# Attention, experts and combination as one program block, with the next slot's rows transposed beside h

## The chip, the cores and the metric

The kernel runs on one core of a Trainium2 chip. The metric is the device time of one execution in microseconds. A run of the kernel before was timed three times; beside these times there is one profiled execution with its trace.

## The reference

One layer with attention and a mixture of experts side by side, all in float32. 4096 tokens (2 batches of 2048) of width 512.

```python
xn = _layernorm(x, axis=-1)
x = x + attention(xn) + ffn(xn)
# attention: 16 query heads of 32, 2 key/value heads, causal
attn = softmax(where(causal, -inf, Q @ K.T / sqrt(32)))
out = (attn @ V) @ Wo + bo
# ffn: 8 experts, width 352, each token goes to its best 2; and one shared expert, width 704
scores = softmax(x @ gate_w)
topk_w, topk_idx = top_k(scores, 2)
g = silu(x @ w_gate[e]) * (x @ w_up[e])
routed = sum over the chosen e of topk_w * (g @ w_down[e])
shared = (silu(x @ sw_gate) * (x @ sw_up)) @ sw_down
out = routed + shared
```

## The kernel before

The program is four blocks, one after the other. A block gives each engine its own list of instructions; engines wait for each other by semaphores, and between blocks all engines meet at a barrier. A matrix product takes its operands as two parts (float32r), `_h` and `_l`, and sums three products: high by high, high by low, low by high. ScalarE (ACT) makes the high part by a copy, VectorE (DVE) the low part by a subtraction.

**Projections** (lines up to 812). Layernorm, queries, keys, values, gate, the shared expert, in 8 batches of 512 tokens. Normalised rows go to `xn_scratch`, queries and keys to scratches in HBM, x + bias + shared expert to `y_scratch`. DVE works out for each token the two slots that it takes.

**Attention** (lines 815 to 1377). 8 units (4 query heads each) of 4 query blocks of 512; a block has 4, 8, 12 or 16 steps of 128 keys. The last unit runs its blocks from the longest to the shortest. Before a block's scores, its row maxima are needed: PE makes scores for them in *pieces* (`piece`, into `p_prep`), DVE takes the maxima, `fin` transposes them and SP copies them by DMA into two extra rows of the queries (`set_max`), beside two rows of ones in the keys. The order is made by a planner: `ATOMS` lists all pieces, `FIRST` of them run ahead of the first scores, and `spread_over_steps` deals the rest to the steps by estimated times. In a step PE makes scores of the next step, ACT the exponentials, PE weighs the values; GpSimd (POOL) adds exponentials for the sums and, in the first 256 steps, issues the 64 scatters that fill the slot table in HBM. `sums` adds up on PE, `invert` on DVE, `weigh_out` on POOL divides, `store_o` on SP stores.

**Experts** (lines 1379 to 1631). Every expert's tokens are rounded up to tiles of 128: 71 slots. `gather` on POOL loads the rows of a slot into one of two buffers `xg`, `transpose_x` on PE transposes them, ACT and DVE split them (`xT_hi`, `xT_lo`) as they split the expert's weights (`weights_gu` in four chunks, `weights_dn` in three). Then PE makes gate and up, ACT silu, DVE h, PE transposes h, and one slot later PE multiplies by the down weights; ACT scales the result (`ye`) and POOL scatters it to `y_scratch` with an add (`give`), each scatter after the landing of the one before. SP loads the eight experts' weights, two under way at a time. The order in PE's list for slot t:

```python
transposes of h (slot t - 1)
gate and up (slot t)
transpose_x(t + 1, 1 - k)
down (slot t - 1)
```

**Combination** (lines 1634 to 1728). Wo is loaded and split; for each of 32 tiles of tokens, SP loads the attention's output (`at`) and `y_in`, ACT and DVE split `at` (`upper`, `lower`), PE multiplies by Wo into one of two PSUM banks, DVE adds y (`acc`), ACT stores.

## Time and profile before

| what | us |
|---|---|
| median of 3 runs (2323.24 to 2328.13) | 2323.5 |
| the profiled execution | 2324.7 |
| its span, first to last instruction | 2323.0 |
| PE busy | 2180.0 (94%) |
| DVE busy | 1474.7 (63%) |
| ACT busy | 1244.0 (54%) |
| POOL busy | 1106.5 (48%) |
| last instruction of the projections starts | 552.5 |
| first of attention starts | 556.2 |
| last of attention starts | 1697.8 |
| first of the experts starts | 1704.7 |
| last of the experts starts | 2212.1 |
| first of the combination starts | 2221.5 |

The span runs from the first to the last instruction; the execution's own time is 1.7 us longer, and 1.2 us above the median. Busy shares are averages over four stages that are bound in different ways, so the sections below read each stage by itself. A matmul's duration in the trace includes its way through the array: the time between the starts of two matmuls is what PE spends on one.

### The profile page before, as it was taken

What the parts mean: (1) busy time and instruction counts of PE and PEld (TensorE: products, weight loads), DVE (VectorE), ACT (ScalarE), POOL (GpSimd) and SP (SyncE); (2) the same over time, 40 slices, a digit from 0 to 9 for tenths busy, and PEclk for the clock granted to TensorE, in tenths of its full rate; (3) what the DMA queues carried; (4) which work ended last, traced back from release to release, by engine and by line L of the source; (5) the groups of instructions that cost most, each with busy time, mean ns of one, the idle gap of its engine ahead of it and who ended that gap; (6) DMA issues with size and microseconds to landing.
All of it is one profiled execution on the core that took longest, in us unless ns stands there. A gap on an engine that the chain in (4) does not pass through costs nothing. (4 is left out here: it accounts for less than half of the span.)

```text
span 2323.0 us, 37451 instructions
## 1 busy us (share of the span) xinstructions
PE 2180.0 (94%) x12572; PEld 1538.1 (66%) x12572; DVE 1474.7 (63%) x2790; ACT 1244.0 (54%) x2341; POOL 1106.5 (48%) x489
## 2 busy tenths in 40 slices
PE   5999999996999999999999999999968999999969
PEld 4787777775555555555555545555447999999857
DVE  4333333335777666676666666765348999999934
ACT  3222221221256565555656556566648999999812
POOL 2211111111157586686848758589714445445400
PEclk9999999997699999999999999999989999999979
DMA  7322333232401102101120110000066444444478
GB/s 217 105 95 92 104 105 105 84 116 65 86 20 38 38 20 55 34 19 38 29 60 20 38 36 22 11 8 9 11 226 176 79 79 76 80 79 74 72 204 258
DMA packets 117630, 178.91 MB, mean 77 GB/s; under 512 B 22880, under 2 KB 47456, under 8 KB 117120
## 3 DMA queue, kind: packets, MB, share of 16 engines
q1 hardware_dynamic: 94448, 130.61, 19.7%
q0 software_dynamic: 18448, 38.24, 9.3%
q10 hardware_dynamic: 4608, 8.39, 0.9%
q8 instruction: 78, 1.28, 0.2%
q14 instruction: 48, 0.39, 0.1%
HBM read 104.95 MB, written 71.70 MB: 76 GB/s over the span
## 5 line engine op out<-in xcount | busy, mean ns | idle before, releaser
L1134 POOL TENSOR_TENSOR prob_sum<-prob_sum,probs 128x2048 f32<-128x2048 f32 x144 | 660.9, 4590 | 338.3 <-ACT probs L1179 326.7
L1179 ACT ACTIVATE probs<-p_sc 128x512 f32<-128x512 f32 (+3 forms) x1184 | 565.9, 531 | 462.1 <-PE p_sc L1321 246.9
L1213 DVE TENSOR_REDUCE chunk_max<-p_prep 128x1 f32<-128x1024 f32 x256 | 304.7, 1216 | 86.0 <-PE p_prep L1298 85.6
L1216 DVE CUSTOM_DVE_ANT_0 masked_scores<-p_prep,masked_tail 128x640 f32<-128x640 f32 (+3 forms) x256 | 253.3, 1019 | 103.8 <-PE p_prep L1298 103.5
L1336 PE MATMUL p_o<-probs,v_all 128*32 128x512 f32 (+3 forms) x2368 | 278.4, 542 | 0.4 <-ACT probs L1179 0.4
L1469 POOL DMA_INDIRECT y_scratch<-ye,slot_token_and_weight x71 | 138.2, 1946 | 239.5 <-ACT ye L1537 239.5
L1554 DVE TENSOR_TENSOR gu_lr<-w_gu,gu_hr 128x704 fp32r<-128x704 f32 x284 | 239.7, 885 | 12.2 <-ACT gu_hr L1502 7.2
L1321 PE MATMUL p_sc<-q_rest,k_early 98*128 98x512 f32 (+3 forms) x608 | 224.8, 403 | 0.0
L1321 PE MATMUL p_sc<-q_rest,k_other 98*128 98x512 f32 (+3 forms) x608 | 220.8, 404 | 1.6 <-ACT probs L1179 0.9
L1298 PE MATMUL p_prep<-k_early,q_rest 96*128 96x512 f32 (+2 forms) x608 | 195.2, 406 | 20.7 <-DVE chunk_max L1213 11.1
L1502 ACT ACTIVATE gu_hr<-w_gu 128x704 fp32r x284 | 208.2, 784 | 7.7 <-issue 3.4
L1298 PE MATMUL p_prep<-k_other,q_rest 96*128 96x512 f32 (+2 forms) x608 | 181.3, 379 | 18.3 <-DVE chunk_max L1213 10.3
L363 POOL TENSOR_TENSOR hT_l<-hf,hT_h 128x512 fp32r<-128x512 f32 x40 | 51.9, 1298 | 300.8 <-ACT hT_h L424 300.8
L1321 PEld LDWEIGHTS p_sc<-q_rest,k_other 98*128 98x128 f32 x608 | 107.9, 189 | 127.4 <-ACT probs L1179 101.0
L1321 PEld LDWEIGHTS p_sc<-q_rest,k_early 98*128 98x128 f32 x608 | 109.5, 190 | 122.2 <-ACT probs L1179 95.5
L1223 DVE CUSTOM_DVE_ANT_0 masked_scores<-p_prep,masked_tail 128x128 f32<-128x128 f32 (+3 forms) x256 | 114.1, 486 | 65.9 <-PE p_prep L1298 65.7
L722 PE MATMUL p_out<-xT_h,gu_h 128*128 128x512 f32 x352 | 141.6, 402 | 7.6 <-ACT act_g L417 7.5
L1298 PEld LDWEIGHTS p_prep<-k_early,q_rest 96*128 96x128 f32 x608 | 109.7, 203 | 57.5 <-DVE chunk_max L1213 21.7
L722 PE MATMUL p_out<-xT_l,gu_h 128*128 128x512 f32 x352 | 140.2, 398 | 0.0
L722 PE MATMUL p_out<-xT_h,gu_l 128*128 128x512 f32 x352 | 140.2, 398 | 0.0
L1298 PEld LDWEIGHTS p_prep<-k_other,q_rest 96*128 96x128 f32 x608 | 105.0, 190 | 45.8 <-DVE chunk_max L1213 16.3
L1563 DVE TENSOR_TENSOR dn_lr<-w_dn,dn_hr 128x512 fp32r<-128x512 f32 (+1 forms) x213 | 133.9, 683 | 1.9 <-ACT dn_hr L1510 1.9
(214 smaller groups left out, 4322.4 us busy)
## 6 DMA issues: line engine op xcount, KB each, us to landing
q_rest<-q_columns_scratch SPq DMA_DIRECT2D x84, 256.0 KB, 4.6
xs<-in_L_attn_x SPq DMA_DIRECT2D x8, 1024.0 KB, 7.9
xn_scratch<-xn SPq DMA_DIRECT2D x8, 1024.0 KB, 5.5
q_columns_scratch<-qT_h SPq DMA_DIRECT2D x32, 256.0 KB, 2.0
q_columns_scratch<-qT_l SPq DMA_DIRECT2D x32, 256.0 KB, 2.0
xr<-in_L_attn_x SPq DMA_DIRECT2D x32, 256.0 KB, 2.9
y_scratch<-y_sb SPq DMA_DIRECT2D x32, 256.0 KB, 2.0
attention_scratch<-o_sb SPq DMA_DIRECT2D x32, 256.0 KB, 4.9
```

The costliest lines, as they stand in the source:

```text
L722: ins = pe.matmul(dst, w_(c), x_[:, c, :], start=(c == 0 and j == 0), stop=(c == DK - 1 and j == 2))
L1134: pool.tensor_tensor(prob_sum[:, b % 2], prob_sum[:, b % 2], probs_of(g), ALU.add).then_inc(added, 1)
L1179: act.activation(probs_of(g)[:, h_, q0:QB], p_sc[:, n % SC_BANKS, q0:QB], ACT.Exp, scale=SCALE).then_inc(exp_done, 1)
L1213: dve.tensor_reduce(chunk_max[:, b % 2, at:at + 1], bank, AX.X, ALU.max).then_inc(x_read, 1)
L1216: dve.tensor_tensor_reduce(out=masked_scores[:, n % 2, 0:cols], in0=bank[:, 0:cols], in1=mask[:, 2 * QB - cols:2 * QB], scale=1.0, scalar= ...
L1298: return pe.matmul(bank[:, at:at + cols], q_[0:KROWS, h_, t * P:(t + 1) * P], k_[0:KROWS, k0:k0 + cols], start=True, stop=True)
L1321: ins = pe.matmul(bank[:, q0:QB], keys(u)[:, kt * P:(kt + 1) * P], queries(block_of(g))[:, h_, q0:QB], start=True, stop=full(g))
L1336: ins = pe.matmul(p_o[h_ * DH:(h_ + 1) * DH, q0:QB], v_, probs_of(g)[:, h_, q0:QB], start=(kt == 0), stop=end_of_block(g))
L1469: pool.indirect_dma_start(y_d, bass.IndirectOffsetOnAxis(slot[:, t, 0:1], 0), ye[:, t % 2], None, compute_op=ALU.add).then_inc(y_stored, 16)
L1502: act.activation(gu_h[:, c], w_gu[:, bass.ds(e, 1), c].rearrange("p a b n -> p (a b) n"), ACT.Copy).then_inc(gu_hi, 1)
L1554: dve.tensor_tensor(gu_l[:, c], w_gu[:, bass.ds(e, 1), c].rearrange("p a b n -> p (a b) n"), gu_h[:, c], ALU.subtract).then_inc(gu_lo, 1)
L1563: dve.tensor_tensor(dn_l[0:r, c, :], w_dn[0:r, bass.ds(e, 1), c, :].rearrange("p a n -> p (a n)"), dn_h[0:r, c, :], ALU.subtract).then_inc ...
```

## The change

The three blocks after the projections become one, without barriers between them. Their tiles share SBUF and PSUM by opening and closing one layer of allocations after the other, and semaphores guard every reuse. Nine things change besides:

- The ones in the keys: POOL sets those of `k_early` in batch 2 of the projections and those of `k_other` at attention's start (two `memset` of 2 x 2048, on DVE before).
- `FIRST` is eight pieces longer: eight of the sixteen pieces of the second block run ahead of the first scores. The planner then deals 6, 5 and 3 atoms to the first three steps instead of 10, 7 and 5, and the same as before to all others.
- Expert 0 is loaded when the last unit of attention begins, expert 1 when the last sums are made, ahead of the last two stores of attention on SP.
- The slot table is loaded, and slots 0 and 1 gathered, in the last unit, on POOL. Slot 0 is transposed on PE ahead of attention's last sums.
- In a slot the transposes of x (slot t + 1) follow those of h (slot t - 1), ahead of gate and up; `p_x` has two banks, and gathers are issued a slot earlier.
- ACT waits for all of attention's stores ahead of slot 0's down weights (`dn_h` lies where they were read from).
- Wo is loaded behind the last expert and split in the last two slots; the first four tiles of `at` are loaded when the last gate/up product is done, and the first is split ahead of the last `ye` on ACT.
- The first y may be loaded when the last scatter has landed; SP waits for that, not a barrier.
- The combination has six PSUM banks instead of two.

The core of the diff:

```diff
+                    if i == 2:
+                        pool.wait_ge(xr_ready, TB * i)
+                        pool.memset(k_early[KROWS:QROWS].bitcast(F32), 1.0).then_inc(k_early_ones, 1)
+                        pool.wait_ge(k_early_ones, 1)
...
-            FIRST = len(pieces_of(0))
+            FIRST = len(pieces_of(0)) + 8
...
+                        if b == LAST_UNIT:
+                            sp.wait_ge(sc_done, HG * block_start(b))
+                            load_expert(sp, 0)
+                sp.wait_ge(x_made, TURN[("sums", len(BLOCKS) - 1)] + 1)
+                load_expert(sp, 1)
                 store_o(len(BLOCKS) - 2)
                 store_o(len(BLOCKS) - 1)
-                for s in o_stored:
-                    sp.wait_ge(s, 16 * len(BLOCKS) // 2)
...
+                    if g == block_start(LAST_UNIT) + 6:
+                        pool.wait_ge(slots_loaded, 16)
+                        gather(pool, 0)
+                        gather(pool, 1)
                 weigh_out(len(BLOCKS) - 1)
...
-                dve.memset(k_early[KROWS:QROWS].bitcast(F32), 1.0).then_inc(ones_set, 1)
-                dve.memset(k_other[KROWS:QROWS].bitcast(F32), 1.0).then_inc(ones_set, 1)
...
+                            if a == len(BLOCKS) - 1:
+                                transpose_x(pe, 0, 0)
                             sums(a)
...
+            def transpose_x(pe, t, k):
+
+                pe.wait_ge(gathered[k], 16 * (t // 2 + 1))
+                wait(pe, xTl_done, t - 1)
+                for c in range(DK):
+                    ins = pe.transpose(p_xs[k][:, c, :], xg[:, k, c * P:(c + 1) * P], ident[:])
+                ins.then_inc(xT_done, 1)
...
+                gather(pool, 2)
+                gather(pool, 3)
                 for t in range(SLOT_TILES):
-                    if t + 3 < SLOT_TILES:
-                        gather(t + 3)
+                    if t + 4 < SLOT_TILES:
+                        gather(pool, t + 4)
                     give(t)
-                pool.wait_ge(y_stored, 16 * SLOT_TILES)
...
+                    if isinstance(t, int) and t == 0:
+                        for s in o_stored:
+                            act.wait_ge(s, 16 * len(BLOCKS) // 2)
...
+                    if here and not after:
+                        wo_upper(act, 0)
+                        wo_upper(act, 1)
...
+                    if before and not here:
+                        wo_upper(act, 2)
+                        wo_upper(act, 3)
+                        upper(act, 0)
...
                         ins.then_inc(hT_done, 1)
+                    if after:
+                        transpose_x(pe, t + 1, 1 - k)
                     if here:
...
                             ins.then_inc(gu_used, 1)
-                    if after:
-                        transpose_x(t + 1, 1 - k)
                     if before:
...
+            IN_RING, BANKS = 4, 6
...
+            def combine_sync(sp):
+                for s in o_stored:
+                    sp.wait_ge(s, 16 * len(BLOCKS) // 2)
+                sp.wait_ge(gu_used, DK * SLOT_TILES)
+                for t in range(IN_RING):
+                    load_at(sp, t)
+                sp.wait_ge(dn_lo, HC * SLOT_TILES)
+                sp.wait_ge(y_stored, 16 * SLOT_TILES)
                 for t in range(TILES):
...
+                wo_lower(dve, 2)
+                wo_lower(dve, 3)
+                lower(0)
                 for t in range(TILES):
                     if t + 1 < TILES:
                         lower(t + 1)
```

PE in the loop over slots, before: from the last matmul of gate and up (`p_ur`) to the first of down (`p_yr`). `p_xr` holds the transposed rows of x.

```order
L1614 MATMUL p_ur<-gu_hr,xT_lr 128x352
L1593 ISA
L1596 MATMUL p_xr<-ident,xg 128x128 [waits xTl_done_r,gathered1]
L1596 MATMUL p_xr<-ident,xg 128x128 x3
L1622 REGISTER_ALU [waits hTl_done_r]
L1625 ISA [waits y_out_r]
L1627 MATMUL p_yr<-dn_hr,hT_hr 128x512 [waits dn_lo]
```

And now, from the transposes of h (`p_hTr`), which follow the last matmul of down, to the first matmul of gate and up:

```order
L1632 MATMUL p_hTr<-ident,h_r 128x128 [waits h_done_r]
L1632 MATMUL p_hTr<-ident,h_r 128x128 x2
L1483 ISA
L1486 MATMUL p_xr<-ident,xg 128x128 [waits xTl_done_r,gathered0]
L1486 MATMUL p_xr<-ident,xg 128x128 x3
L1639 ISA [waits xTl_done_r]
L1642 MATMUL p_gr<-gu_hr,xT_hr 128x352 [waits gu_lo]
```

The four transposes of x have left the place between up and down and stand behind those of h.

SP at the end of attention, before: the last stores, the barrier and the load of expert 0.

```order
L1093 DMA attention_scratch<-o_sb 128x512 [waits o_ready] x3
L815 UNCONDITIONAL_BRANCH [waits o_stored1,o_stored0]
L1441 UNCONDITIONAL_BRANCH [waits barrier_Pool_Activation_PE_DVE_SP_release]
L1448 DMA w_gu<-in_L_ffn_w_gate 128x4x352
L1450 DMA w_gu<-in_L_ffn_w_up 128x4x352
L1452 DMA w_dn<-in_L_ffn_w_down 128x2x512
L1454 DMA w_dn<-in_L_ffn_w_down 96x512
```

And now, from the third last store on; the first load is that of expert 1, the second that of expert 2:

```order
L1104 DMA attention_scratch<-o_sb 128x512 [waits o_ready]
L1462 DMA weights<-in_L_ffn_w_gate 128x4x352 [waits x_made]
L1464 DMA weights<-in_L_ffn_w_up 128x4x352
L1466 DMA weights<-in_L_ffn_w_down 128x2x512
L1468 DMA weights<-in_L_ffn_w_down 96x512
L1104 DMA attention_scratch<-o_sb 128x512 [waits o_ready] x2
L1462 DMA weights<-in_L_ffn_w_gate 128x4x352 [waits w_loaded_even]
```

The last two stores stand behind a whole expert's load, and no barrier is left.

ACT from the last two slots into the combination, before: `ye` are the slots' outputs, `hT_hr` the upper part of the last slot's h.

```order
L1537 ACTIVATE ye<-p_yr,slot_token_and_weight 128x512 [waits y_stored_r,y_done_r]
L1520 ACTIVATE hT_hr<-p_hTr 128x384 [waits hT_done_r]
L1537 ACTIVATE ye<-p_yr,slot_token_and_weight 128x512 [waits y_stored_r,y_done_r]
L1379 UNCONDITIONAL_BRANCH
L1705 UNCONDITIONAL_BRANCH [waits barrier_Pool_Activation_PE_DVE_SP_release]
L1718 ACTIVATE wo_h<-wo 128x512 [waits wo_loaded]
L1710 ACTIVATE at_h<-at 128x512 [waits at_loaded0]
```

And now:

```order
L1577 ACTIVATE ye<-p_yr,slot_token_and_weight 128x512 [waits y_stored_r,y_done_r]
L1553 ACTIVATE hT_hr<-p_hTr 128x384 [waits hT_done_r]
L1680 ACTIVATE wo_h<-wo 128x512 [waits wo_loaded] x2
L1691 ACTIVATE at_h<-at 128x512 [waits dn_lo,at_loaded0]
L1577 ACTIVATE ye<-p_yr,slot_token_and_weight 128x512 [waits y_stored_r,y_done_r]
L1691 ACTIVATE at_h<-at 128x512 [waits at_loaded1]
L1691 ACTIVATE at_h<-at 128x512 [waits a_done,at_loaded2]
```

Two parts of Wo and the first tile of `at` are split ahead of the last `ye`; the second tile of `at` comes behind it.

## Rows read from the trace of the kernel before

**Rows 1.** Stretches, core 0: start:end, length, busy (instructions) of five engines, clock, DMA share, GB/s

```profile
1960.00:2204.00 244.00, 243.88 (x1449) 226.24 (x1447) 237.17 (x361) 228.47 (x396) 119.66 (x72) 1.00 0.45 77
...
2230.00:2232.00 2.00, 2.00 (x5) 1.59 (x6) 2.00 (x4) 1.07 (x3) 0.00 (x0) 0.50 1.13 335
```

**Rows 2.** Timeline, start of attention: start, duration, engine, line, operation, tiles, count, [idle before]

```profile
557.25 0.29 POOL L1122 TENSOR_SCALAR_AFFINE_SELECT masked_tail<-masked_tail 128x128 f32<-128x128 f32 x1
...
560.75 2.45 PE L1298 MATMUL p_prep<-k_early,q_early 96*128 96x128 f32 x6 [8.27 <-DVE ones_v L1269]
...
561.70 0.29 DVE L1223 CUSTOM_DVE_ANT_0 masked_scores<-p_prep,masked_tail 128x128 f32<-128x128 f32 x1 [1.00 <-PE p_prep L1298]
...
577.95 0.79 PE L1321 MATMUL p_sc<-q_early,k_early 98*128 98x512 f32 x1 [8.51 <-DMA q_early<-max_T]
...
581.44 0.82 DVE L1216 CUSTOM_DVE_ANT_0 masked_scores<-p_prep,masked_tail 128x640 f32<-128x640 f32 x1 [9.71 <-PE p_prep L1298]
...
590.64 0.82 DVE L1216 CUSTOM_DVE_ANT_0 masked_scores<-p_prep,masked_tail 128x640 f32<-128x640 f32 x1
```

**Rows 3.** Timeline, from the last sums of attention to the experts' first slot

```profile
1695.80 0.72 DVE L1258 STREAM_TRANSPOSE sum_T<-p_prep 128x512 f32<-128x512 f32 x1 [5.67 <-PE p_prep L1350]
...
1696.84 0.71 DVE L1264 STREAM_TRANSPOSE inv_sum<-inv_T 128x512 f32<-128x512 f32 x1
...
1704.69 0.39 SPq L1448 DMA_DIRECT2D w_gu<-in_L_ffn_w_gate  x1
...
1716.03 3.30 DVE L1554 TENSOR_TENSOR gu_lr<-w_gu,gu_hr 128x704 fp32r<-128x704 f32 x4 [0.99 <-ACT gu_hr L1502]
...
1717.07 0.63 PE L1614 MATMUL p_gr<-gu_hr,xT_hr 128*128 128x352 f32 x1 [3.47 <-DVE gu_lr L1554]
...
1723.83 0.55 PE L1606 MATMUL p_hTr<-ident,h_r 128*128 128x128 f32 x3 [0.95 <-DVE h_r L1581]
```

**Rows 4.** Timeline, from the last slot's output to the combination's third tile

```profile
2211.17 0.69 ACT L1537 ACTIVATE ye<-p_yr,slot_token_and_weight 128x512 f32<-128x512 f32 x1 [4.88 <-DMA y_scratch<-ye,slot_token_and_weight]
...
2212.14 1.55 POOL L1469 DMA_INDIRECT y_scratch<-ye,slot_token_and_weight  x1 [4.38 <-ACT ye L1537]
...
2229.77 0.79 PE L1680 MATMUL p_a<-wo_h,at_h 128*128 128x512 f32 x1 [19.50 <-DVE at_l L1688]
...
2237.92 0.39 PE L1680 MATMUL p_a<-wo_h,at_h 128*128 128x512 f32 x1
```

**Rows 5.** Timeline of POOL, scatters under the loads: the first and the fourth of four

```profile
1733.76 2.27 POOL L1469 DMA_INDIRECT y_scratch<-ye,slot_token_and_weight  x1 [9.67 <-ACT ye L1537]
...
1763.32 1.56 POOL L1469 DMA_INDIRECT y_scratch<-ye,slot_token_and_weight  x1 [6.15 <-ACT ye L1537]
```

**Rows 6.** Timeline, one steady slot of the experts: PE and DVE

```profile
1952.73 0.60 PE L1596 MATMUL p_xr<-ident,xg 128*128 128x128 f32 x4
...
1953.09 0.48 PE L1627 MATMUL p_yr<-dn_hr,hT_hr 128*128 128x512 f32 x1
...
1954.08 0.52 DVE L1581 TENSOR_TENSOR h_r<-p_ur,act_gr 128x352 f32<-128x352 f32 x1
...
1955.27 0.49 PE L1606 MATMUL p_hTr<-ident,h_r 128*128 128x128 f32 x3
...
1959.42 0.60 PE L1596 MATMUL p_xr<-ident,xg 128*128 128x128 f32 x4
```

**Rows 7.** Timeline of SP, weight loads: the first issue for expert 2 and for expert 3

```profile
1714.84 0.37 SPq L1448 DMA_DIRECT2D w_gu<-in_L_ffn_w_gate  x1
...
1722.11 0.37 SPq L1448 DMA_DIRECT2D w_gu<-in_L_ffn_w_gate  x1
```

**Rows 8.** DMA issues, 2211 to 2230 us: tiles, queue, operation, count, KB each, median us to landing

```profile
wo<-in_L_attn_Wo SPq DMA_DIRECT2D x4, 256.0 KB, 3.5
...
y_in<-y_scratch SPq DMA_DIRECT2D x4, 256.0 KB, 6.0
...
y_scratch<-ye,slot_token_and_weight POOLq DMA_INDIRECT x1, 4.9
```

More of the change, by code:

```diff
@@ L982, in spread_over_steps @@
                 lead = 6.0
-                points = [(0.0, ends[0])]
+                points = [(0.0, sum(vector_time(a) for a in ATOMS[:FIRST]))]
                 for b in range(1, len(BLOCKS)):
@@ L992, in spread_over_steps @@
                     hull.append(pt)
-                beside, n, given = [], FIRST, ends[0]
+                beside, n, given = [], FIRST, sum(vector_time(a) for a in ATOMS[:FIRST])
                 for g in range(NG):
@@ L1193, in _, with attention_vector @@
                 take_out(len(BLOCKS) - 1)
-            @block.vector
-            def _(dve):
+            def attention_vector(dve):
                 def piece(a):
@@ L1581, in body @@
                         dve.tensor_tensor(h[:, 0:H], p_u[:, 0:H], act_g[:], ALU.mult).then_inc(h_done, 1)
+                    if here and not after:
+                        wo_lower(dve, 0)
+                        wo_lower(dve, 1)
                     if after:
-                        xT_lo(t + 1)
+                        xT_lo(dve, t + 1, 1 - k)
                         weights_gu(t + 1, e, REST)
@@ L1588, in _, with experts_tensor @@
                 both_slots(dve, body)
[L1590 to L1599 removed]
+            def experts_tensor(pe):
                 def body(t, k):
```

294 lines of the change are left out of this document (152 added, 142 removed).

## The prediction

> **What bounds the kernel now.** I read the busy tenths over the span first. They show a PE that is busy nearly everywhere and four stages: projections to 552 us, attention from 556 us, experts from 1705 us, combination from 2221 us. Then I read the stretches: in the steady slots of the experts PE is busy 243.88 of 244 us, DVE 237.17, ACT 228.47 [rows 1]; so PE sets a slot's time there, and DVE and ACT follow closely. What is not bound by PE is the seams between stages, so I read the timeline around each seam. The reader should see three holes.
>
> At the start of attention PE gets its first matmul at 560.75 us because it waits for memsets on DVE, and DVE stands idle 9.71 us after the first maxima, while these go through a DMA to the queries: the first scores come at 577.95 us, the next piece at 581.44 us [rows 2]. At the hand-over to the experts DVE ends attention at 1697.55 us, the weight loads are issued at 1704.69 us, and the first gate/up matmul starts at 1717.07 us [rows 3]. At the end ACT waits 4.88 us for an earlier scatter before it writes the last slot's rows, POOL scatters them at 2212.14 us, and the first matmul of the combination starts at 2229.77 us, 19.50 us idle behind it [rows 4]. In between nothing changes its order except the place of the transposes within a slot.
>
> **The sum.** All terms are on the time axis of the profiled execution (2324.7 us, 1.7 us more than its span; 1.2 us above the median of the runs shown).
>
> *Start of attention, 11 us gained.* The ones in the keys are set by POOL in an earlier stage (early keys) or beside the first pieces (other keys), so PE need not wait for DVE. The mask is the next limit: POOL ends it at 557.54 us, so DVE's first piece comes at some 557.7 us and not 561.70 us: 4.0 us [rows 2]. Then eight pieces of the second block stand ahead of the first scores. They took DVE 581.44 to 590.64 us, 9.2 us, and now fit in the 9.71 us hole [rows 2]. If DVE paced all of the first block, 4.0 + 9.2 = 13.2 us would be gained; if PE paced it, the gain is that of the first scores plus PE's share of eight pieces. The first scores cannot start before 577.95 - 4.0 us (the maxima's DMA) nor before PE has made the eighth piece, which needs DVE's sixth: about 1.5 us later. That gives 2.5 us and, with 0.7 us of PE for each of eight pieces (an estimate from 2.45 us for the first six matmuls, two to a piece [rows 2]), 5.6 us: 8.1 us. I take 11: DVE had the longer waits there, but PE was not far behind. The ends 8 and 13 stay for the range. POOL's two memsets cost nothing: no work of POOL is due at either place; if that cover went, a memset would cost 2 us once, half of the 4.0 that the two and the ones took on DVE's path.
>
> *Hand-over to the experts, 19 us gained, 2 given back.* Without the barrier nothing of slot 0 waits for a load issued at 1704.69 us: expert 0 comes a unit earlier, the slot table and two gathers in the last unit (three more instructions on POOL; they stand between adds whose results are needed several steps later, so 0; at most 1.56 us, what a scatter takes of POOL [rows 5], for each). PE's four transposes of slot 0 go ahead of the last sums and push them by 0.36 us [rows 6]. So DVE ends attention at 1697.9 us; the first low part takes 0.83 us (3.30 us for four [rows 3]); the first gate/up matmul starts at 1698.7 us instead of 1717.07 us: 18.3 us. Slot 0 then took 6.76 us to the transposes of h at 1723.83 us [rows 3], with slow first matmuls (0.63 us); PE idles only 3 us now, so I add 0.7: 19, ends 18.3 and 20.
>
> Against this stands the new wait of ACT for the last two stores of attention, ahead of slot 0's down weights, with h, ye and all later slots queued behind it on ACT. On SP's queue these stores now follow the load of expert 1. That load is issued when the last sums are made, at 1695.80 + 0.36 us [rows 3, 6], and loads come through at 7.27 us each, seen when SP is released for the next two [rows 7]; with some 2 us of latency it ends at 1705.4 us, the stores about 1.5 us later, 1707 us. ACT wants the down weights about when h of slot 0 is turned, 6.8 us after the first gate/up matmul, at 1705 us. If the stores overtake the load, nothing is lost; if they wait, 2 us. I take 2, since the two releases lie one load apart, as loads served one behind the other would have them. The page "DMA: Bandwidth & Descriptors" of the Trainium skill (section on queues, rings and completion order) says that on each DMA engine descriptors are consumed in ring order, though completion is not first in, first out for an issuing engine; by its first half the sum holds the 2 us, by the second alone it would be 2 us better, and the releases in these rows agree with the first.
>
> *First slots under the weight loads, 2 us lost.* While the loads run, the scatters pace the slots: POOL's scatters start at 1733.76 us and, three later, at 1763.32 us, 9.85 us apart, against a slot of 6.69 us [rows 5, 6]. Each scatter waits for the landing of the one before it, and ACT's ye too. That chain stays. The loads end about 12 us earlier than before, but the slots start 17 to 19 us earlier, so some 6 us more of the slots lie under loads: 6 x 3.16/9.85 = 2 us. Ends: 0, if gathers a slot ahead free as much, and 6.3, two more slow slots. One expert is in use for several slots, so no later slot waits for weights.
>
> *Steady slots, 0.* Per slot the same 7 transposes, 24 and 9 matmuls remain; only the order changes. The 4 transposes of x take 0.36 us before the first down matmul, and the stretch from there to h's transposes holds just 9 matmuls [rows 6]: I see no gap that joining them would close. Gathers get a slot of lead more, but in the steady stretch PE had 0.12 us of idle in all [rows 1], so there is nothing to win.
>
> *Hand-over to the combination, 12.8 us gained.* Wo's split moves into ACT's and DVE's waits in the last two slots, among them the 4.88 us [rows 4]; the first tiles of attention are loaded when gate/up ends. PE can do tiles 0 and 1 at once. Then a new wait decides: DVE adds tile 0 before it splits tile 2, and that add needs y, which SP may load only after the last scatter. The scatter starts at 2212.14 us and lands 4.9 us later [rows 4, 8]; y takes between 3.5 us (Wo's load, first in an empty queue) and 6.0 us (y beside other loads) [rows 8]. I take 4.0, near the empty queue: 2221.0 us. An add and a split of 128x512 on DVE (0.71 us for one of that size [rows 3]) put tile 2 at 2222.4 us, against 2237.92 us: 15.5 us. The six banks don't help past this. PE has then stood some 6 us; at 2230 us, after its stand, the granted clock was 0.50 (1.2 GHz) [rows 1], and two tiles took 8.15 us against at most 5.7 us later (30 tiles to the end of the span at 2323.0 us): 2.7 us to pay again. 15.5 - 2.7 = 12.8; ends 10.8 (y in 6.0 us) and 16 (3.5 us, clock kept). From tile 2 on PE sets the pace as before.
>
> Sum: 11 + 19 - 2 - 2 + 12.8 = 38.8, say 39 us: 2285.7 us for an execution like the profiled one, 2284.5 us as the median.
>
> **Rivals.** (1) *The slots become slower, and the kernel with them.* Now h's transposes stand at PE's head right behind the down matmuls, and those of x and gate/up behind them. Today the x transposes fill 0.36 us there. h was ready at 1954.60 us; PE will ask for it at 1955.27 - 0.36 = 1954.91 us [rows 6], a margin of 0.3 us. If DVE comes later than that, each 0.1 us costs 7 us over 70 slots. The kernel is slower than before when h is 0.3 + 0.56 us late (39 us lost); at 0.3 + 0.7 it takes 2333 us. For it: DVE is busy 97% [rows 1], and on PE's queue a late h stops data that are ready. Against it: down ends earlier, so ACT and DVE start earlier too, and PE is what they wait for now. The page "TensorE: Matmul & The Clock Gate" (Part 2) of the Trainium skill says that matmuls stay in program order and only weight loads are pulled ahead; by it PE could not slip the x transposes past a late h, and no row here shows such a case. (2) *The slots slip a little*, 0.1 to 0.3 us past the margin: 7 to 21 us lost, 2291 to 2306 us. (3) *The seams pay less*: the start is paced by PE (8), the combination by y (10.8), and ACT's and POOL's new waits stop the hand-over for 10 us: 2297 to 2315 us. That the change does not do what it says, an empty hole that stays, belongs here. (4) *The seams pay more*: PE's clock returns earlier in the first block, since PE is fuller there, and the gathers' lead removes slow slots: 2262 to 2272 us. For it: half clock at the seams [rows 1]; against it: the pieces still wait for DVE.
>
> **How the numbers follow.** The forecast 0.74 (its ends, terms not all bad at once: 2273 to 2297 us), rival 1 0.05, rival 2 0.09, rival 3 0.06, rival 4 0.06. The range 2271 to 2299 us holds the forecast, half of rival 2 and a little of 3 and 4: 8 in 10. About 0.2%, 4.6 us, is what a measurement of this kernel can tell from no change; 2318.9 us is the edge. Faster: all but rival 1 and the worst of 2 and 3 together, 0.92; the same 0.03; slower 0.05.
>
> **What would show it.** The first piece on DVE about 5 us after the projections' last add and eight pieces before the first scores; PE's first gate/up matmul within 4 us of the last sums; ACT waiting about 2 us for attention's stores ahead of slot 0's down weights; 6.7 us between h's transposes in the steady slots, with PE never idle; four or so slow slots; two tiles of the combination, then PE idle for y, then no more. I am wrong if the steady slot is over 6.8 us, if PE waits for h in most slots, or if a seam keeps its old length.

## The result, and the profile after

The changed kernel took 2287.73 us (median of 4 runs, 2284.31 to 2289.0) against 2323.4 us, 35.7 us less. The ratio taken over the single runs is 0.9839 (95% interval 0.9822 to 0.9856); the two medians alone give 0.9846. The forecast was 2284.5 us with a range of 2271 to 2299 us, so the time lies inside it, 3.2 us above the forecast. The profiled execution took 2289.0 us with a span of 2287.3 us, 35.7 us shorter than the span of before. Laid side by side, the two traces give for each seam:

| term | forecast | profiled |
|---|---|---|
| projections (last add of y at 552.52 us before, 554.16 us now) | none | -1.6 |
| start of attention (to the sums of the second block) | +11 | +12.1 |
| last unit of attention | 0 (-0.4 counted in the next term) | -6.0 |
| last sums to the first scatter of the experts (37.96 us before, 21.29 us now) | +19 - 2 | +16.7 |
| first scatter to the ninth (63.01, 65.90) | -2 | -2.9 |
| ninth scatter to the last (415.37, 413.17) | 0 | +2.2 |
| last scatter to the end of the span (110.86, 95.63) | +12.8 | +15.2 |
| sum | +38.8 | +35.7 |

A seam is the stretch from the end of one stage to the full pace of the next. The projections were hardly edited. In the executions profiled for this document with the same code there, that last add came between 552.05 and 554.32 us, so 1.6 us are no more than the variation from one execution to the next.

**Start of attention.** The timeline of the changed kernel at the places of [rows 2]:

```profile
559.21 0.29 DVE L1241 CUSTOM_DVE_ANT_0 masked_scores<-p_prep,masked_tail 128x128 f32<-128x128 f32 x1 [1.27 <-POOL masked_tail L1135]
...
576.49 0.63 PE L1340 MATMUL p_sc<-q_early,k_early 98*128 98x512 f32 x1
...
600.87 0.50 PE L1340 MATMUL p_sc<-q_rest,k_early 98*128 98x512 f32 x1 [2.51 <-DMA q_rest<-max_T]
```

The first piece comes 5.05 us behind the projections' last add, 9.18 us before: the 4.1 us from the mask and the ones are there. The first scores come 22.33 us behind it (25.43 before), with the eight pieces ahead of them. A new wait appears: PE stands 2.51 us for the second block's maxima. PE's clock is seen in the stretches, first of the kernel before, then of the changed one (start:end, length, busy time and count of PE, its weight loads, DVE, ACT and POOL, granted clock as a share of 2.4 GHz, DMA share, GB/s):

```profile
560.00:589.00 29.00, 16.79 (x44) 11.65 (x44) 14.81 (x52) 3.37 (x6) 0.00 (x0) 0.50 0.56 114
...
589.00:624.00 35.00, 34.23 (x109) 20.08 (x111) 26.02 (x51) 8.40 (x18) 0.00 (x0) 0.50 0.44 92
```

```profile
560.00:589.00 29.00, 24.59 (x67) 16.11 (x68) 20.50 (x61) 4.35 (x8) 2.12 (x2) 0.50 0.72 147
...
589.00:600.00 11.00, 8.19 (x49) 5.17 (x47) 10.27 (x22) 2.64 (x8) 0.00 (x0) 0.99 0.91 195
...
603.00:610.00 7.00, 6.85 (x23) 4.44 (x23) 5.30 (x12) 3.16 (x6) 0.00 (x0) 0.52 0.00 0
...
640.00:650.00 10.00, 10.00 (x71) 4.65 (x74) 3.98 (x5) 3.47 (x6) 0.00 (x0) 0.66 0.06 22
```

Before, PE had 0.50 of its clock (1.2 GHz) until 624 us; it was busy 16.79 of 29 us first. Now it is busy 24.59 us in the same stretch, and has the full clock from 589 us, but for two falls: it is at half clock from 603 to 610 us, after PE had been busy 9.85 of the 14 us from 589 us on, and again for some 7 us between 640 and 650 us, after it had been busy 8.98 of the 10 us ahead. The sums of the first block come 15.2 us earlier (59.27 us behind the projections' last add, 74.47 before), those of the second 12.1 us.

How much of this gain is left goes with the clock. Ten profiled executions have this start: the change's own and those of experiments 1 to 3 and 7 to 12 below. Over the 62 us from 36 us behind the last add on, the mean granted clock was 0.92 in five of them, and the second block's sums came 13.1 to 13.8 us earlier than before the change; it was 0.89 in four, with 11.5 to 12.1 us, and 0.86 in one, with 10.2 us. In the kernel before it was 0.71.

**Last unit of attention.** This is where the forecast missed. POOL before, and PE's sums of the last unit's first block:

```profile
1591.31 28.24 POOL L1134 TENSOR_TENSOR prob_sum<-prob_sum,probs 128x2048 f32<-128x2048 f32 x6
...
1629.01 1.07 PE L1356 MATMUL p_prep<-prob_sum,ones_v 128*32 128x512 f32 x8 [2.96 <-POOL prob_sum L1134]
```

And in the changed kernel, with the load of the slot table and the two gathers:

```profile
1579.59 0.60 POOL L1174 DMA_DIRECT2D slot_token_and_weight<-slot_scratch  x1
...
1581.46 18.79 POOL L1150 TENSOR_TENSOR prob_sum<-prob_sum,probs 128x2048 f32<-128x2048 f32 x4
...
1600.41 1.01 POOL L1473 DMA_INDIRECT xg<-xn_scratch,slot_token_and_weight  x1 [0.16 <-POOL prob_sum L1150]
...
1601.72 0.97 POOL L1473 DMA_INDIRECT xg<-xn_scratch,slot_token_and_weight  x1 [0.30 <-issue]
...
1602.71 18.68 POOL L1150 TENSOR_TENSOR prob_sum<-prob_sum,probs 128x2048 f32<-128x2048 f32 x4
...
1621.44 1.94 PE L1377 MATMUL p_prep<-prob_sum,ones_v 128*32 128x512 f32 x8 [5.39 <-POOL prob_sum L1150]
```

Before, POOL made eight additions without a gap (37.65 us; the line above shows six of them), and PE stood 2.96 us for the last of them. Now three DMA issues stand in that row. They take 0.60, 1.01 and 0.97 us with small gaps; the row starts 0.6 us later and takes 39.9 us from its first to its last addition instead of 37.65. PE stands 5.39 us. During that stand its clock falls: the granted clock is 0.50 from 1621.4 to 1623.4 us, where it was 1.00 after the stand of 2.96 us before the change, and the next eight matmuls take 1.94 us instead of 1.07. The sums of this block come 54.21 us behind those of the block before (50.45 us before the change): 3.8 us. Those of the next block lose 1.5 us more, and the last sums 0.7 us, with the transposes of slot 0 ahead of them (forecast 0.4).

**Hand-over to the experts**, at the places of [rows 3]:

```profile
1691.31 0.72 DVE L1276 STREAM_TRANSPOSE sum_T<-p_prep 128x512 f32<-128x512 f32 x1 [1.00 <-PE p_prep L1371]
...
1695.34 0.63 PE L1642 MATMUL p_gr<-gu_hr,xT_hr 128*128 128x352 f32 x1 [3.52 <-DVE gu_lr L1587]
...
1702.27 0.55 PE L1632 MATMUL p_hTr<-ident,h_r 128*128 128x128 f32 x3 [1.39 <-DVE h_r L1614]
...
1704.37 1.68 ACT L1543 ACTIVATE dn_hr<-weights 128x512 fp32r x3 [0.87 <-DMA attention_scratch<-o_sb]
```

From the last sums to the first matmul it is 4.03 us, 21.27 us before: 17.2 us. Forecast were 18.3 and, counted from the sums as here, the 0.4 for the transposes ahead of them: 18.7. The transposes of h follow 6.93 us behind the first matmul (6.76 before), and ACT waits 0.87 us for the stores of attention; forecast were 2.

**Slots.** POOL's scatters number 0, 3, 4, 8 and 68, beside [rows 5]:

```profile
1712.60 2.46 POOL L1502 DMA_INDIRECT y_scratch<-ye,slot_token_and_weight  x1 [7.11 <-ACT ye L1577]
...
1741.61 1.57 POOL L1502 DMA_INDIRECT y_scratch<-ye,slot_token_and_weight  x1 [5.62 <-ACT ye L1577]
...
1750.94 1.57 POOL L1502 DMA_INDIRECT y_scratch<-ye,slot_token_and_weight  x1 [6.43 <-ACT ye L1577]
...
1778.50 2.06 POOL L1502 DMA_INDIRECT y_scratch<-ye,slot_token_and_weight  x1 [3.77 <-ACT ye L1577]
...
2178.93 2.02 POOL L1502 DMA_INDIRECT y_scratch<-ye,slot_token_and_weight  x1 [5.12 <-ACT ye L1577]
```

Four distances are slow now (10.27, 9.82, 8.92 and 9.33 us), three before (10.14, 9.96, 9.46). From scatter 8 to 68 a slot takes 400.43 / 60 = 6.674 us, 6.719 us before. A stretch in the middle, and h of one slot on DVE with its transposes on PE, beside [rows 1, 6]:

```profile
1951.00:2151.00 200.00, 200.00 (x1201) 186.87 (x1200) 198.56 (x301) 185.52 (x331) 90.44 (x60) 1.00 0.45 79
...
1948.13 0.52 DVE L1614 TENSOR_TENSOR h_r<-p_ur,act_gr 128x352 f32<-128x352 f32 x1
...
1949.20 0.49 PE L1632 MATMUL p_hTr<-ident,h_r 128*128 128x128 f32 x3
```

PE is never idle. h ends at 1948.65 us and PE turns it from 1949.20 us: 0.55 us between, 0.67 us before. The margin did not shrink by the 0.36 us of the x transposes, as h comes earlier too: it ends 1.69 us behind the start of the last gate/up matmul, 2.03 us before. ACT's silu, which h needs, now waits 0.50 us for these matmuls and did not wait for them before.

**Hand-over to the combination**, beside [rows 4, 8]:

```profile
2191.67 1.55 POOL L1502 DMA_INDIRECT y_scratch<-ye,slot_token_and_weight  x1 [4.25 <-ACT ye L1577]
...
2196.52 1.76 SPq L1712 DMA_DIRECT2D y_in<-y_scratch  x4
...
2199.35 0.69 DVE L1742 TENSOR_TENSOR acc<-p_a,y_in 128x512 f32<-128x512 f32 x1 [6.72 <-DMA y_in<-y_scratch]
...
2200.70 0.79 PE L1722 MATMUL p_a<-wo_h,at_h 128*128 128x512 f32 x1 [4.68 <-DVE at_l L1729]
```

Two tiles run while the last scatter is made. SP issues y 4.85 us behind the scatter's start (4.9 forecast), DVE adds 2.8 us later (4.0 forecast, 3.5 at the least), and PE goes on with tile 2 after 4.68 us, 9.03 us behind the scatter (10.3 forecast, 25.78 before). From there to the end it is 86.6 us, 85.08 before: 1.5 us more for the clock (0.50 granted from 2200.7 to 2203.5 us, 1.00 from 2203.7 us on), not 2.7.

### The profile page after: what moved, and what is told of

Read it like the earlier page. It is cut to its first block, busy times and chain, and to the rows that moved or that the text cites. A ratio compares the mean times of both kernels' runs of the same rounds, so it can differ in the third digit from the quotient of the medians.

```text
span 2287.3 us, 37357 instructions
## 1 busy us (share of the span) xinstructions
PE 2174.9 (95%) x12572; PEld 1536.9 (67%) x12572; DVE 1473.6 (64%) x2788; ACT 1232.7 (54%) x2341; POOL 1091.8 (48%) x491
## 4 chain that ended last, share of the span: by engine, by line
PE 62%; DVE 6%; DMA 3%; POOL 3%; issue 1%; ACT 1%; SPq 0%; ACTq 0%; POOLq 0%; DVEq 0%
PE p_sc L1340 12%; PE p_o L1355 11%; PE p_prep L1317 10%; PE p_yr L1653 6%; PE p_ur L1642 5%; PE p_gr L1642 5%; PE p_prep L1371 4%; PE p_a L1722 4%; POOL prob_sum L1150 2%; DMA y_scratch<-ye,slot_token_and_weight 2%; DVE chunk_max L1231 2%; DVE masked_scores L1234 2%; PE p_sc L1343 1%; DVE masked_scores L1241 1%; PE p_prep L1377 1%; PE p_hTr L1632 1%
## 5 line engine op out<-in xcount | busy, mean ns | idle before, releaser
L1502 POOL DMA_INDIRECT y_scratch<-ye,slot_token_and_weight x71 | 129.2, 1820 | 258.1 <-ACT ye L1577 258.1
L1587 DVE TENSOR_TENSOR gu_lr<-weights,gu_hr 128x704 fp32r<-128x704 f32 x284 | 240.6, 888 | 7.8 <-ACT gu_hr L1532 5.1
L1317 PE MATMUL p_prep<-k_early,q_rest 96*128 96x512 f32 (+2 forms) x608 | 191.2, 399 | 23.1 <-DVE chunk_max L1231 12.1
L1532 ACT ACTIVATE gu_hr<-weights 128x704 fp32r x284 | 208.6, 787 | 7.8 <-DMA weights<-in_L_ffn_w_up 4.6
L1317 PE MATMUL p_prep<-k_other,q_rest 96*128 96x512 f32 (+2 forms) x608 | 181.9, 380 | 18.1 <-DVE chunk_max L1231 10.3
L1596 DVE TENSOR_TENSOR dn_lr<-weights,dn_hr 128x512 fp32r<-128x512 f32 (+1 forms) x213 | 135.1, 689 | 1.2 <-ACT dn_hr L1543 1.2
```

Source lines behind the costliest of these rows:

```text
L1317: return pe.matmul(bank[:, at:at + cols], q_[0:KROWS, h_, t * P:(t + 1) * P], k_[0:KROWS, k0:k0 + cols], start=True, stop=True)
L1532: act.activation(gu_h[:, c], w_gu[:, bass.ds(e, 1), c].rearrange("p a b n -> p (a b) n"), ACT.Copy).then_inc(gu_hi, 1)
L1587: dve.tensor_tensor(gu_l[:, c], w_gu[:, bass.ds(e, 1), c].rearrange("p a b n -> p (a b) n"), gu_h[:, c], ALU.subtract).then_inc(gu_lo, 1)
```

## The experiments

All times are medians of four or five runs, ratios against the kernel before on the same chip. Differences from the change are those of the medians, taken on several chips, on which the kernel before had 2323.35 to 2325.23 us. The change's own runs spread over 4.7 us, so for less than 3 us the trace decides and not the time. A rival falls when the run shows what it rules out.

**1. Gathers where POOL is idle.**

```diff
-                    if g == block_start(LAST_UNIT) + 2:
+                    if g == block_start(len(BLOCKS) - 1) + 3:
                         pool.wait_ge(scattered, 16 * len(scatters))
...
-                    if g == block_start(LAST_UNIT) + 6:
                         pool.wait_ge(slots_loaded, 16)
                         gather(pool, 0)
                         gather(pool, 1)
```

(All of it stands ahead of the second last `weigh_out` now.)

> The load of the slot table and the two gathers are issued on POOL ahead of the second last weigh_out, where POOL stands idle, and not among the adds of the last unit's first block. Theory: there the three DMA instructions stood in a row of adds without a gap, the last of which the block's sums wait for; this cost 3.8 us at these sums and 1.5 us at the next ones. The sums of the last unit's first block then come 50.5 us behind those of the block before, not 54.2, and the time falls by 5 us, to some 2282.5. Rival: the load of expert 0, which was also added in this block, slows it; then the distance stays 54.2 us and the time is the same.

2282.27 us, ratio 0.9818 (0.9805 to 0.9831). POOL, and PE's sums, as shown above for the other two:

```profile
1578.13 37.66 POOL L1150 TENSOR_TENSOR prob_sum<-prob_sum,probs 128x2048 f32<-128x2048 f32 x8
...
1615.84 1.06 PE L1376 MATMUL p_prep<-prob_sum,ones_v 128*32 128x512 f32 x8 [3.02 <-POOL prob_sum L1150]
```

The eight additions stand without a gap again, PE waits 3.02 us and not 5.39, the eight matmuls take 1.06 us, and the sums come 50.45 us behind those of the block before. In the eleven other experiments that block takes 50.44 us where the gathers are late (two) and 54.2 us where they are not (nine). The load of expert 0 was still in that block, so the rival falls. The 1.5 us at the next sums are less sure: that block took 34.5, 34.5 and 36.0 us in the three runs with late gathers, 35.0 to 37.5 us in the others. From the first of these sums to the last the unit takes 116.84 us here, 122.07 in the change and 116.11 before it: 5.2 of the 6.0 us were the gathers.

**2. Transposes of x behind gate and up again.** In the loop over slots on PE:

```diff
-                    if after:
-                        transpose_x(pe, t + 1, 1 - k)
                     if here:
...
                             ins.then_inc(gu_used, 1)
+                    if after:
+                        transpose_x(pe, t + 1, 1 - k)
```

> The transposes of x go back behind gate and up, all else stays. Theory: that the transposes of x and h stand together is what shortened a steady slot by 0.044 us; slots then take 6.717 us again and not 6.673, 2.7 us in all. Rival 1: the gathers' lead of a slot did it; the slots keep 6.673 us and the time is the same. Rival 2: PE waits a little for h in each slot because the x transposes no longer stand behind it; then the slots become shorter than 6.673 us here.

2286.84 us, ratio 0.9845 (0.9831 to 0.9859): the same time. Scatters 8 and 68:

```profile
1774.69 2.06 POOL L1502 DMA_INDIRECT y_scratch<-ye,slot_token_and_weight  x1 [2.97 <-ACT ye L1577]
...
2176.59 1.94 POOL L1502 DMA_INDIRECT y_scratch<-ye,slot_token_and_weight  x1 [5.20 <-ACT ye L1577]
```

401.90 / 60 = 6.698 us a slot. That lies between the two expectations: 0.025 us of the 0.045 went with the place of the transposes, 0.020 stayed.

**3. The same, and the gathers a slot later.**

```diff
                 gather(pool, 2)
-                gather(pool, 3)
                 for t in range(SLOT_TILES):
-                    if t + 4 < SLOT_TILES:
-                        gather(pool, t + 4)
+                    if t + 3 < SLOT_TILES:
+                        gather(pool, t + 3)
```

> The transposes of x behind gate and up, as in the other run, and the gathers a slot later too, as before the change. Theory: of the 0.045 us that a steady slot became shorter, 0.025 came from the place of the transposes and 0.020 from the gathers' lead; the slots take 6.717 us. Rival: the 0.020 us come from the second bank for the transposed rows, which stays; the slots keep 6.698 us. Either way within 2 us of the other run.

2288.11 us, ratio 0.9854 (0.9839 to 0.9869); 6.697 us a slot. The gathers' lead is worth nothing in the steady slots; my theory falls. What the rival names, the second bank, is the nearest thing left, but it was not taken away, so the 0.020 us stay open.

**4. No extra pieces ahead of the first scores.**

```diff
-            FIRST = len(pieces_of(0)) + 8
+            FIRST = len(pieces_of(0))
```

> The eight extra pieces ahead of the first scores are taken back. Theory: of the 12.1 us that the start of attention gained, 4.1 come from the mask and the ones, and 8 from the pieces, with PE's clock, which comes back some 30 us earlier; the sums of the first block then stand some 81 us behind the last add of the projections (84.5 before the change, 69.3 after), and the time rises by 8 us. Rival: the pieces only move, and are given back within the second block: 3 us or less.

2295.44 us, ratio 0.9873 (0.9858 to 0.9888): 7.7 us more than the change, with all four runs above all of the change's. The size is as expected. (The distances in the expectation are 10 us too large: the rows give 74.47 us before the change and 59.27 in it, so it means some 71.) The first block's sums come 70.27 us behind the last add. PE is busy 17.61 of the 29 us from 560 us on, little more than before the change, and over the 62 us used above its mean clock is 0.75. The profiled execution itself took 2302.77 us, most of the four, and had lost the whole gain by the second block's sums (109.05 us behind the projections' last add, 109.04 before the change), so the size is taken from the median and not from its trace.

**5. The ones on DVE again, with the extra pieces.**

```diff
+                dve.memset(k_early[KROWS:QROWS].bitcast(F32), 1.0).then_inc(k_early_ones, 1)
+                dve.memset(k_other[KROWS:QROWS].bitcast(F32), 1.0).then_inc(k_ones_set, 1)
                 dve.memset(ones[:], 1.0).then_inc(ones_set, 1)
```

(POOL's two go, and PE waits for all three ahead of its first piece.)

> The ones in the keys are set by DVE at attention's start again, ahead of the first pieces, with the eight extra pieces kept. Theory: the first piece then comes 4 us later, and the 4 us stay to the end: 2291.7 us. Rival: what follows waits for something else (the clock, the copies of the maxima), so that the 4 us are made up within the first two blocks and the time rises by less than 2 us; the run without the extra pieces, whose profile had lost them by the second block's sums, speaks for this.

2292.94 us, ratio 0.9857 (0.9841 to 0.9874): 5.2 us more, with all four runs above all of the change's. The first piece comes 9.30 us behind the last add and not 5.05, the second block's sums 105.91 us and not 96.94, at a mean clock of 0.83 over the same 62 us. The 4 us are not made up, and the rival falls; how much more than 4 us is lost, these runs do not settle (this execution took longest of its four, and the intervals of the two ratios overlap).

**6. All sixteen pieces of the second block ahead.**

```diff
-            FIRST = len(pieces_of(0)) + 8
+            FIRST = len(pieces_of(0)) + 16
```

> All sixteen pieces of the second block stand ahead of the first scores, not eight. Theory: eight fill DVE's idle time; eight more push the first scores back by 8 to 9 us, and give back as much less than they save later (PE's clock, and the wait of 2.5 us for the second block's maxima): 2 to 6 us slower. Rival: DVE sets the pace of the first two blocks, so that the order of its pieces costs nothing, and the earlier maxima gain 2 to 4 us.

2288.39 us, ratio 0.985 (0.9834 to 0.9867), no difference from the change; the first scores come 31.58 us behind the projections' last add and not 22.33, as the theory had it, but the first block's sums 58.86 us, 59.27 in the change, and the second's 94.66 us, 96.94 in the change and 95.27 at the least in the ten executions above. The mean clock over the 62 us is 0.93. That is neither expectation in full: the eight further pieces cost nothing, as the rival had it, and what they gain in this trace does not show in the times.

**7. Attention's last stores ahead of expert 1's load.**

```diff
+                store_o(len(BLOCKS) - 2)
+                store_o(len(BLOCKS) - 1)
                 sp.wait_ge(x_made, TURN[("sums", len(BLOCKS) - 1)] + 1)
                 load_expert(sp, 1)
-                store_o(len(BLOCKS) - 2)
-                store_o(len(BLOCKS) - 1)
```

> SP issues attention's last two stores ahead of expert 1's load. Theory: ACT's 0.87 us of waiting for these stores, ahead of slot 0's down weights, came from the load in front of them; the wait goes and the first scatter comes 0.9 us earlier, the time falls by 0 to 1 us. Rival: the stores themselves take that long; the wait stays and the time is the same or, with expert 1's load later, 1 us more.

2289.83 us, ratio 0.985 (0.9836 to 0.9863). The last store lands after 2.9 us and not 9.7, and ACT's wait is gone. So the load in front of the stores made them late. The first scatter comes 20.86 us behind the last sums and not 21.29; the other runs with the change's order have 21.0 to 22.5, so of these 0.4 us little is sure. But the loads end later, five distances of scatters are slow and not four (first to ninth scatter 67.90 us, 65.90 in the change): nothing is won.

**8. Weight loads spread over the slots.**

```diff
                 for e in range(2, E):
-                    load_expert(sp, e)
+                    def pace(part):
+                        sp.wait_ge(y_stored, 16 * (1 + 2 * (4 * (e - 2) + part)))
+                    pace(0)
+                    load_expert(sp, e, pace)
```

(`pace` stands ahead of each of an expert's four DMAs. This holds only as long as the experts' tokens are spread about evenly, some 9 of the 71 slots for each of the 8 experts; with some experts nearly empty, a slot would want weights that wait for a later slot.)

> The loads of experts 2 to 7 are spread: each of the 24 DMAs waits for two more scatters to have landed. Theory: scatters 1 to 4 come 10.27, 9.82, 8.92 and 9.33 us apart because they land late beside the weight loads; spread, the first slots take 6.7 us, 11.6 us less in all, of which the loads take back up to 0.2 us in each of the slots they now lie in: 6 to 11 us less time. Rival: the first slots are slow for another reason (the queue of gathers, ScalarE's order): they stay at 9 to 10 us and the time changes by under 2 us.

2279.53 us, ratio 0.9801 (0.9787 to 0.9814): 8.2 us less than the change. Scatters 0 and 4:

```profile
1712.11 2.46 POOL L1508 DMA_INDIRECT y_scratch<-ye,slot_token_and_weight  x1 [7.33 <-ACT ye L1583]
...
1739.58 1.57 POOL L1508 DMA_INDIRECT y_scratch<-ye,slot_token_and_weight  x1 [3.55 <-ACT ye L1583]
```

27.47 us for four slots, 38.34 us in the change. The DMA issues (tiles, queue, operation, count, KB each, median us to landing) under the loads, first of the change, 1700 to 1745 us, then of this run, 1690 to 1760 us:

```profile
weights<-in_L_ffn_w_gate SPq DMA_DIRECT2D x5, 704.0 KB, 10.2
...
y_scratch<-ye,slot_token_and_weight POOLq DMA_INDIRECT x4, 8.5
```

```profile
weights<-in_L_ffn_w_gate SPq DMA_DIRECT2D x2, 704.0 KB, 4.6
...
y_scratch<-ye,slot_token_and_weight POOLq DMA_INDIRECT x8, 5.3
```

A scatter lands after 8.5 us beside the loads in a row and after 5.3 us with the loads spread; in the change's steady slots, beside no load, it is 5.2 us. Each scatter waits for the one before and for ACT's rows behind it, so a slot under the loads takes a landing and a little more. The price is in the later slots: 6.701 us each from scatter 8 to 68, 1.6 us in all. The Trainium skill's page "DMA: Bandwidth & Descriptors" (section on queues, rings and completion order) says that a DMA's semaphore is written only after every earlier write of that DMA engine, across its queues; by that a scatter beside a deep row of loads completes late although it has a queue of its own, and the two landing times agree with it. They agree as well with plain sharing: between 1700 and 1745 us the change's DMA engines moved 340 GB/s and were over 90% busy in every part of it, while in this run, from 1690 to 1760 us, they moved 133 GB/s. No run here tells the two apart.

**9. Four tiles split ahead in the combination.** Four buffers of `at_h` and `at_l`, and:

```diff
-                lower(0)
+                for t in range(SPLIT - 1):
+                    lower(t)
                 for t in range(TILES):
-                    if t + 1 < TILES:
-                        lower(t + 1)
+                    if t + SPLIT - 1 < TILES:
+                        lower(t + SPLIT - 1)
```

(ACT likewise with `upper`; SP loads tiles 4 to 7 ahead of its wait for the last scatter.)

> In the combination four tiles of the attention's output are split instead of two (four buffers of at_h and at_l), and the next four are loaded, before the first y is wanted. Theory: PE's hole of 4.68 us ahead of tile 2 came from DVE's add of tile 0, which waits for y, ahead of tile 2's split; without it PE goes through, keeps its clock, and the time falls by 6 us (4.7 and 1.3 for half clock). Rival: the adds and stores, now four tiles behind, set the end: 2 us or less.

2294.07 us, ratio 0.987 (0.9855 to 0.9885): 6.3 us slower, against both theory and rival. PE went through its first tiles without a hole, but later ACT stood for each second tile, and SP, which waited for the adds, took 8.5 us for its first eight loads of y:

```profile
2211.85 0.63 ACT L1692 ACTIVATE at_h<-at 128x512 fp32r<-128x512 f32 x1 [6.00 <-DMA at<-attention_scratch]
...
2218.34 0.63 ACT L1692 ACTIVATE at_h<-at 128x512 fp32r<-128x512 f32 x1 [4.37 <-DMA at<-attention_scratch]
...
2197.78 8.50 SPq L1716 DMA_DIRECT2D y_in<-y_scratch  x8
```

The load of tile t + 4 stood on SP behind the wait for an add, and a ring of four with tiles split three ahead left it about one tile's time to land; the next run gives it four tiles more.

**10. The same with a ring of eight.** A second four places for `at`, and SP loads four tiles ahead of the one whose y it loads:

```diff
-                    if t >= IN_RING:
+                    if IN_RING <= t < TILES - IN_RING:
                         sp.wait_ge(at_lo, t - IN_RING + 1)
-                        load_at(sp, t)
+                        load_at(sp, t + IN_RING)
```

> As the run with four tiles split ahead, but the ring of loaded tiles has eight places instead of four, so that a load no longer stands on SP behind a wait for an add that is only just due. Theory: in that run PE went through its first six tiles without a hole, as expected, and lost it all later to loads that came late (ACT waited 4 to 6 us for each second one); with eight places the 6 us of the first expectation are gained: 2281.5 us. Rival: the combination beyond its first tiles is bound by its DMAs (three of 256 KB for each 2.72 us), and the hole only comes later: no gain, or a loss.

2282.17 us, ratio 0.9822 (0.9807 to 0.9837): 5.6 us less than the change. From 2187 us on PE has no hole:

```profile
2187.00:2215.00 28.00, 28.00 (x113) 22.65 (x113) 12.65 (x20) 7.22 (x12) 1.55 (x1) 0.91 0.83 246
```

From the last scatter to the end it is 88.95 us, 95.63 in the change. The 5.6 us stand on medians whose runs overlap (2278.31 to 2288.11 us here); the pair without and with this edit on one chip in the next paragraph shows 6.9 us, with no overlap.

Some 2 us are given away ahead of that. The four loads of `at_odd` come beside the second last scatter, which lands after 6.5 us (4.7 in the change), and ACT waits for it with the last slot's rows:

```profile
2191.59 0.69 ACT L1577 ACTIVATE ye<-p_yr,slot_token_and_weight 128x512 f32<-128x512 f32 x1 [4.92 <-DMA y_scratch<-ye,slot_token_and_weight]
```

In the change that wait is 3.17 us, and the last two slots take 12.74 us, here 14.57. It is what experiment 8 found of the first slots, at the other end.

**11, 12. Together.** Edits 1 and 8, and edits 1, 8 and 10:

> Gathers late and loads spread, together. Theory: the two pay in different stretches and add up: 5.4 and 8.2 us less than the change, some 2274 us. Rival: an earlier start of the slots brings them under other loads again, and 3 us or more of the sum are lost.

> Gathers late, loads spread, and four tiles split ahead with the ring of eight. Theory: all three add up, 2268 us. Rival: as for the ring of eight alone, then no better than the run without it.

2274.11 us, ratio 0.9786 (0.9773 to 0.98), and 2267.18 us, ratio 0.9762 (0.9749 to 0.9776). Both add up within 1 us of what was expected; the last is 20.5 us faster than the change by the medians. In it the second last scatter lands after 7.5 us, the last two slots take 15.77 us, and PE stands 2.13 us ahead of one of the combination's first tiles, so there is more to gain at this place.

## Why the prediction came out as it did

**The step that failed** is the one on POOL in the term of the hand-over to the experts: the slot table and two gathers "stand between adds whose results are needed several steps later, so 0". In the first block of the last unit POOL is the engine that ends last: its additions follow each other without a gap and PE already waited for the last one. I had priced a gather at 1.56 us at most but had not looked at POOL's row at that place. Rows 5, from which the 1.56 us come, also hold a scatter of 2.27 us; the gathers took 1.01 and 0.97, so it was not the price of one that failed but that POOL's time there was put at nothing. The seam lost 6.0 us: 5.2 by the gathers (experiment 1, which took 5.5 us off the time), and 0.7 at the last sums, where 0.4 were forecast for the transposes. The Trainium skill's page "Perfetto Trace Analysis" (section on DMA instructions from GpSimd) says that the window which the profile shows for such a DMA is the writing of its descriptors and not the moving of the data; the rows agree: 1.01 and 0.97 us of POOL's own time, where the two gathers land after 3.5 us (median).

**Start of attention.** The size held (12.1 for 11; 10.2 to 13.8 in the profiled executions that had the same start), and by the medians its two parts come near it: 5.2 us from the ones (experiment 5) and 7.7 us from the pieces (experiment 4), each known to some 3 us. But the way was not the one told. I had filled DVE's hole; what the rows show besides is a PE whose clock returns at 589 us and not at 624 us, which I had put under the rival that the seams pay more. The gain goes with the mean clock in all runs shown, from 14.4 us at 0.93 down to 0 at 0.75. That a size reckoned without the clock came out right is partly luck.

**Hand-over to the experts.** 16.7 us for 17, but the steps were off and cancel. The first matmul gained 17.2 us and not 18.7. The 0.7 us for faster first matmuls did not come: PE had stood 3.52 us, the first one took 0.63 us again, and the transposes of h came 0.2 us later behind it than before. Against that, the rest of the slot lost 0.4 us and not 2. The wait for the stores was there, with 0.87 us, and came from the load ahead of them (experiment 7). The Trainium skill's page "DMA: Bandwidth & Descriptors" (section on queues, rings and completion order) says that a DMA engine takes descriptors in ring order; the last store agrees with it, which landed after 9.7 us behind the load and 2.9 us ahead of it. Undoing the wait is worth nothing, because the loads end later instead.

**First slots.** -2.9 us for -2, by the mechanism told: one more slow slot. Experiment 8 shows the cause, scatters that land late beside the loads; why they do stays open.

**Steady slots.** Forecast 0; 0.045 us a slot were gained, of which 0.025 with the transposes' place. The rival of a late h did not come: PE was never idle, and h had 0.55 us to spare. The end of the slots took 0.5 us back.

**Hand-over to the combination.** The wait told of decided: tile 2's split stands behind the add of tile 0, that behind y. The term was too small by 2.4 us, as y came after 2.8 us and not 4.0, and the clock cost 1.5 and not 2.7. (By its own figures, 8.15 us for two tiles against 5.7, that last sum is 2.5.) Experiment 10 shows the order on DVE to be the cause of the hole: with it changed, and loads early enough, the hole is gone.

So a missed term of -6.0 us and the -1.6 us of the projections were made up for the most part by the steady slots (+2.2), the combination (+2.4) and the start (+1.1). That the total came within 3.2 us is in part luck: terms that have nothing to do with each other cancelled. What stays open is the 0.020 us a slot that neither the place of the transposes nor the gathers' lead explains.

## What to carry to other kernels

Before an instruction is put on an engine "that has time", read that engine's row at that very place: an engine at 48% over the kernel was the last to finish in one block, and three short DMA issues there cost more than 5 us. Loads that nobody waits for can still set the pace, where a chain of other DMAs must land one behind the other; spread them. When work is moved ahead of a wait, move its loads ahead of that wait too, or the hole comes back further on.

## What the runs showed of the hardware

A scatter's time to landing was 8.5 us beside weight loads in a row, 5.3 us with the loads spread and 5.2 us beside none, on a queue of its own.

PE's clock fell with little idle time of PE, and not in each execution of the same code. Between 640 and 650 us PE was busy 10.00 of 10 us at 0.66 of its clock in the profiled execution of the change. In that of experiment 1 the same stretch had 1.00:

```profile
640.00:650.00 10.00, 9.88 (x82) 4.91 (x82) 5.89 (x9) 4.23 (x8) 0.58 (x1) 1.00 0.09 27
```

In the 10 us ahead of this stretch PE had been busy 8.98 us in the change's execution and 9.11 us in that of experiment 1, at 1.00 in both. At the start of attention the mean clock of ten executions with the same start ran from 0.86 to 0.92, and the second block's sums came 10.2 to 13.8 us earlier than before the change with it; part of the spread of some 4 us between executions of one kernel lies there.
